# Criss-cross attention on eight cores: the low parts of the own tile, computed by GpSimd or by VectorE

### What does this kernel compute?

```python
x = _L0_conv_ref(x, Wq, bq, Wk, bk, Wv, bv, gamma)   # x: (4, 512, 128, 128) float32

q = einsum('oc,bchw->bohw', Wq, x) + bq    # 64 channels
k = einsum('oc,bchw->bohw', Wk, x) + bk    # 64 channels
v = einsum('oc,bchw->bohw', Wv, x) + bv    # 512 channels
energy_H = einsum('bchw,bciw->bhwi', q, k); diagonal of energy_H = -inf
energy_W = einsum('bchw,bchj->bhwj', q, k)
attn = softmax(concatenate([energy_H, energy_W], -1), -1)
attn_H, attn_W = attn[..., :h], attn[..., h:]
out = einsum('bciw,bhwi->bchw', v, attn_H) + einsum('bchj,bhwj->bchw', v, attn_W)
return gamma[0] * out + x
```

### What does the change do?

The function `own_low` moves from GpSimd's program to VectorE's. GpSimd issued it for group g+2 ahead of `keep_own(g)`; VectorE issues it for group g+4 at the end of turn g, behind its copies of the transposed lines of g+3. Operands, shapes and number (29) stay.

```diff
--- before.py
+++ after.py
@@ -439,12 +439,6 @@
                         nc.gpsimd.tensor_copy(own[half_rows(odd), g.n * PAIRS + pair],
                                               new[half_rows(pair), odd]).then_inc(own_ok, 1)
 
-            def own_low(g):
-
-                pool.wait_ge(own_hi_ok, g.n - NATIVE + 1)
-                nc.gpsimd.tensor_tensor(own_part(t_lo, g), own_tile(g), f32(own_part(t_hi, g)),
-                                        ALU.subtract).then_inc(own_lo_ok, 1)
-
             def xc_low(c, r):
 
                 pool.wait_ge(xch_ok, c.line(r + 1))
@@ -464,10 +458,6 @@
                                         ALU.subtract).then_inc(wv_split, 1)
 
             for g in range(NR):
-                if g + 2 >= NATIVE and row(g + 2):
-
-                    wait(pool, own_ok, g * 4)
-                    own_low(row(g + 2))
                 keep_own(row(g))
 
             pool.wait_ge(own_ok, NR * 4)
@@ -613,6 +603,12 @@
             dve.wait_ge(wsplit, 1)
             nc.vector.tensor_tensor(wqk_lo[:, :, :], wqk[:, :, :], f32(wqk_hi[:, :, :]), ALU.subtract).then_inc(wsplit, 1)
 
+            def own_low(g):
+
+                dve.wait_ge(own_hi_ok, g.n - NATIVE + 1)
+                nc.vector.tensor_tensor(own_part(t_lo, g), own_tile(g), f32(own_part(t_hi, g)),
+                                        ALU.subtract).then_inc(own_lo_ok, 1)
+
             def scale_bias():
 
                 dve.wait_ge(b_in, 2 * 16)
@@ -774,6 +770,8 @@
                 for r in turn.turned_lines() if turn else ():
                     if turn.turned(r) % 2 == 1:
                         keep_turned(turn, r)
+                if g + 4 >= NATIVE and row(g + 4):
+                    own_low(row(g + 4))
                 if g == WV_SPLIT:
                     scale_bias()
                 if g == NR - 1:
```

### What did one profiled run look like?

The page is one execution under the profiler, slowest core; times in us unless marked ns, Lnnn a source line. Parts: engine busy times, 40 slices in busy tenths (PEclk is TensorE's granted clock), DMA queues, the critical chain, the costliest instruction groups (busy, mean ns, idle before and its releaser), DMA issues.

```text
span 506.8 us, 11267 instructions; the slowest of 8 cores (503.8 to 506.8 us)
## 1 busy us (share of the span) xinstructions
PE 477.0 (94%) x3194; PEld 365.0 (72%) x3194; DVE 312.2 (62%) x622; ACT 224.6 (44%) x588; POOL 287.5 (57%) x297
## 2 busy tenths in 40 slices
PE   2799999999999999967999999999999999999997
PEld 1676667676667676625888888888888888888885
DVE  0335555555555555556677777777777777777773
ACT  1445656565656565553344244424442444244410
POOL 1246666666666666383664666466646664666470
PEclk9979999999999999977999999999999999999999
DMA  7998999999999999975285568556855685568222
GB/s 172 310 341 282 295 316 306 324 313 319 312 326 307 300 302 271 331 218 172 83 246 143 158 204 240 147 159 202 241 144 163 201 237 145 167 202 234 99 83 84
DMA packets 26769, 115.29 MB, mean 227 GB/s; under 512 B 3262, under 2 KB 3262, under 8 KB 16606
## 3 DMA queue, kind: packets, MB, share of 16 engines
q1 hardware_dynamic: 26710, 114.57, 73.4%
HBM read 80.94 MB, written 33.55 MB: 226 GB/s over the span
## 4 chain that ended last, share of the span: by engine, by line
PE 82%; ACT 7%; issue 5%; DMA 3%; SPq 1%; DVE 1%; ACTq 0%; DVEq 0%
PE ps_y L971 12%; PE ps_y L973 12%; PE ps_y L972 12%; PE ps_t L927 7%; PE ps_z L919 6%; PE ps_t L961 6%; PE ps_p L905 5%; PE ps_z L946 3%; PE ps_z L944 3%; DMA tiles<-x_rows 3%; PE ps_z L945 3%; ACT probs L524 3%; PE ps_y L859 3%; PE ps_y L858 3%; PE ps_y L860 3%
## 5 line engine op out<-in xcount | busy, mean ns | idle before, releaser
L451 POOL TENSOR_TENSOR x_lo<-tiles,x_hi 128x512 fp32r<-128x512 f32 x64 | 82.5, 1292 | 106.0 <-ACT x_hi L549 105.9
L971 PE MATMUL ps_y<-wv_hi,t_hi 128*128 128x512 f32 x256 | 105.8, 413 | 0.6 <-DVE t_lo L717 0.6
L559 ACT ACTIVATE t_hi<-ps_t 128x512 fp32r<-128x512 f32 x64 | 38.1, 595 | 148.0 <-PE ps_t L961 148.0
L445 POOL TENSOR_TENSOR t_lo<-tiles,t_hi 128x1024 fp32r<-128x1024 f32 x29 | 68.5, 2361 | 60.4 <-ACT t_hi L495 60.4
L973 PE MATMUL ps_y<-wv_hi,t_lo 128*128 128x512 f32 x256 | 100.4, 392 | 0.0
L972 PE MATMUL ps_y<-wv_lo,t_hi 128*128 128x512 f32 x256 | 99.8, 390 | 0.0
L457 POOL TENSOR_TENSOR xb<-tiles,gbv 128x512 f32<-128x512 f32 x64 | 82.5, 1290 | 1.2 <-DVE ost L747 1.2
L747 DVE SCALAR_TENSOR_TENSOR ost<-ps_y,scale,xb 128x512 f32<-128x512 f32 x64 | 48.0, 750 | 45.3 <-PE ps_y L973 43.4
L439 POOL COPY qk_own<-qk_row 64x128 f32<-64x128 f32 x128 | 52.2, 408 | 35.8 <-DVE qk_row L635 23.4
L712 DVE COPY row_lines<-ps_t 128x512 f32<-128x512 f32 x40 | 27.7, 691 | 70.9 <-PE ps_t L927 70.9
L919 PE MATMUL ps_z<-row_lines,joined 128*64 128x512 f32 x256 | 63.8, 620 | 0.0
(11 more groups left out here) (73 smaller groups left out, 831.9 us busy)
## 6 DMA issues: line engine op xcount, KB each, us to landing
tiles<-x_rows SPq DMA_DIRECT2D x31, 1024.0 KB, 9.0
row_sums<-ost SPq DMA_DIRECT2D x64, 256.0 KB, 6.5
tiles<-x_cols SPq DMA_DIRECT2D x16, 1024.0 KB, 9.2
tiles<-row_sums SPq DMA_DIRECT2D x15, 1024.0 KB, 7.8
out<-ost SPq DMA_DIRECT2D x15, 1024.0 KB, 6.0
row_lines<-x_lines SPq DMA_DIRECT2D x15, 512.0 KB, 10.0
row_lines<-x_lines SPq DMA_DIRECT2D x17, 256.0 KB, 9.6
tiles<-x_rows SPq DMA_DIRECT2D x4, 256.0 KB, 8.3
```

Of the source, the lines that this page charges most:

```text
L445: nc.gpsimd.tensor_tensor(own_part(t_lo, g), own_tile(g), f32(own_part(t_hi, g)), ALU.subtract).then_inc(own_lo_ok, 1)
L451: nc.gpsimd.tensor_tensor(x_lo[:, r, :], x_col(c, r), f32(x_hi[:, r, :]), ALU.subtract).then_inc(xcl_ok, 1)
L971: nc.tensor.matmul(bank, t_hi[:, r, l], wv_hi[:, ck, :], start=ck == 0, stop=False)
```

### What were the times without the change?

| what | value |
|---|---|
| time, median of 3 runs (lowest to highest) | 506.41 us (506.34 to 507.11) |
| profiled execution: its own time / span of its slowest core | 508.34 us / 506.8 us |
| busy in that span: PE, DVE, ACT, POOL | 477.0, 312.2, 224.6, 287.5 us |
| from 150 to 200 us (row groups): PE, DVE, ACT, POOL busy | 47.96, 27.69, 29.03, 31.30 us |
| the same stretch: granted clock, DMA share | 1.00, 0.99 |
| low part on GpSimd (L445): number, mean | 29, 2361 ns |

### What was expected?

TensorE, busy nearly all the time in the row groups, was taken as the bound. Added waits of 0.9 us per four groups, 6.2 times, gave 5.6 us, rounded to 5.2; with 506.4 that made 511.6 us, range 509.0 to 514.2.

### What happened to the run time?

New time over old: 1.0157, so slower.

The changed kernel took 514.28 us, the median of five runs (513.22 to 515.41), against 506.41 us before (505.57 to 507.11). The ratio is 1.0157 with a 95% interval of 1.0142 to 1.0172: slower by 7.9 us. The forecast was 511.6 us with a range from 509.0 to 514.2.

The account below looks back on a forecast made before the run.

Parts of the forecast that it names:

- Nothing to gain on GpSimd: Row groups: taking 2.36 us a group off GpSimd gains nothing, since TensorE did not wait for the low part.
- The length of the new instruction: VectorE's new 128x1024 instruction: estimated at 1.2 us, from 693 ns at 128x512.
- Which turns pay: Row groups: two of four, where VectorE's copy is the last, lose time; the other two cost nothing.
- How much each: Groups ending with VectorE's copy: 0.5 us in one, about 0.4 us in the one before; 0.9 us in four.
- The hand-over of 0.25 us from ScalarE to TensorE: Chain's end, from exponentials to TensorE: 0.25 us, giving 159.75 against 159.25.
- The number of turns and the deduction for slack: Of 29 low parts some four lie in the start; 25 groups give 5.6 us, rounded down to 5.2 for unseen slack.
- The way to the other side: Row groups: transfers, 0.99 busy, set the pace; 0.5 us of waiting is made up, time stays 506.4 us; within 0.2%: 0.10.

### Why was the prediction right in its mechanism and wrong in its size?

**The cause.** The change put a subtraction of 1.22 us on VectorE between its last copy of a transposed line and its two reductions that give ScalarE the maxima for the exponentials, which TensorE then transposes. In two of every four turns of the row loop (a turn is one pass, for one group of four lines) the last copy is VectorE's own, this is the longest chain, and TensorE waits for its end. Of the 1.22 us about 0.5 us gets through. In one such turn the exponentials start 1.68 us behind the end of the copy instead of 0.66, which is 1.02 us later; TensorE used to start its transposes 0.72 us behind the last exponential and now starts them 0.26 us behind it, which takes up 0.46 us; 0.56 us is left. That makes about 0.5 us in each of 15 turns, 7.87 us from the first transposes of exponentials to the 31st on one core, and the kernel took 7.9 us more. It is shown from four sides, against a kernel before at 506.78 us: with the same 29 subtractions placed ahead of the copies the kernel took 506.60 us; with GpSimd computing the low parts as before and VectorE doing a subtraction of the same size, whose result nobody uses, behind its copies, 512.78 us; with only the 15 low parts in turns that end with VectorE's own copy moved, 513.11 us; with only the other 14 moved, 506.54 us.

**Nothing to gain on GpSimd: right.** The prediction said that taking 2.36 us a group off GpSimd gains nothing, since TensorE never waited for the low part. With all low parts on VectorE, but ahead of its copies, the ratio to the kernel before was 0.9996.

**The length of the new instruction: right.** It was estimated at 1.2 us from the same subtraction at half the size (693 ns). Duration in the changed kernel, min/median/max in ns:

```profile
L609 DVE TENSOR_TENSOR t_lo<-tiles,t_hi x29: 1214/1215/1218, 30.3 to 213.4; 128x1024 fp32r<-128x1024 f32 x29
```

**Which turns pay: right. How much each: slightly low.** The prediction had 0.5 and 0.4 us in the two turns whose last copy is VectorE's and nothing in the two others, 0.9 us in four. Measured were 0.56, 0.48 and -0.03 for the other two together, 1.01 in four. The missing 0.07 us a turn comes to 1.0 us over 15 turns. The hand-over of 0.25 us from ScalarE to TensorE, which the prediction used without a row for it, measured 0.26.

**The number of turns and the deduction for slack: wrong.** This step failed: "Of 29 low parts some four lie in the start, where TensorE waits for transfers; 25 groups give 6.2 times 0.9, or 5.6 us, rounded down to 5.2 for slack that I don't see." No turn was absorbed in the start. On core 4 the very first of these turns grew from 6.06 to 6.55 us, the full half microsecond: TensorE's one long wait for transfers, 9.0 us, ends at 9.00 us, well ahead of the first transposes of exponentials at 24.59. Fifteen turns at 0.52 us are 7.8 us. The slack taken off was not there either; the steady turns from the third to the 31st alone lengthened by 7.4 us (175.75 to 183.16). Had the prediction counted the 15 turns at its own price of 0.45 us, it would have come to 6.8 us and 513.2; as it was, the result passed the upper end of the range, 514.2 us, by 0.1. So the 2.7 us between the forecast of 5.2 and the 7.9 measured are 1.1 for the turns left out, 0.4 for the slack, 1.0 for the price of a turn and 0.3 for a single turn (next paragraph), less some 0.2 in the other turns: the price of a turn missed as much as the count did.

**One item that was not forecast.** One turn, the eighth, took 7.04 us instead of 6.76 in the changed kernel, 7.03 with the unused subtraction and 7.06 with only 15 low parts moved; the kernel before and the two kernels that lost no time do not have it. It is 0.28 us, once, and it lies between the first reduction and ScalarE's exponentials, which start 0.63 us behind its end instead of 0.35. Why was not tried.

**The way to the other side did not happen.** It was that the transfers, busy 0.99 of the time, set the pace and the waiting is made up before the next tile lands. On core 1 their share from 100 to 150 us fell from 0.98 to 0.93 and their rate from 317 to 302 GB/s, and the turns grew by what reached TensorE from the chain on VectorE. Had the transfers set the pace, the turns would have kept their length.

**Why two profiled spans alone mislead.** In the two profiled executions the median core's span rose from 504.85 to 510.45 us, 5.6 us, and would have seemed to bear the forecast out. But the profiled execution before took 508.34 us, 1.9 above its kernel's median, while over all executions the cores' spans rose by 7.5 us on average, from 503.3 to 510.8. Part of the difference is the clock. On core 4, in the 25 us from the 31st transposes on, the granted clock was 0.73 before and 0.86 after, and from those transposes to the end it needed 291.5 us before and 289.6 after. With the low parts ahead of the copies, or with only the 14 others moved, it needed 291.0; with the unused subtraction 289.3, and with only the 15 moved 289.2. So this small gain goes with the longer turns. Averaged over cores and executions, the granted clock was 0.991 in the three kernels that lost time and 0.988 to 0.989 in the others. Why it is higher there was not tried. In the start, too, a core can lose some three microseconds, and the slowest of eight sets the time. On cores 6 and 1 of the changed kernel, from 14 to 32 us (in this view: the stretch, its length, busy us and number of instructions of PE, PEld, DVE, ACT and POOL, granted clock, DMA share, GB/s):

```profile
14.00:32.00 18.00, 15.34 (x110) 11.56 (x110) 6.58 (x16) 7.28 (x16) 3.19 (x8) 0.81 0.98 310
```

```profile
14.00:32.00 18.00, 15.72 (x139) 12.36 (x138) 8.63 (x20) 9.07 (x22) 4.74 (x12) 1.00 1.00 329
```

Core 6, at a granted clock of 0.81 there, reached its second transposes of exponentials at 33.13 us and ended at 513.6; core 1, at 1.00, reached them at 30.01 and ended at 509.1. Turns counted on equal stretches at an equal granted clock are free of that.

### What carries over to other kernels?

An instruction that moves to an engine with idle time is free only if that idle time lies where the instruction is put. Put it ahead of the wait that makes the engine idle, not behind it: the same 29 instructions cost 7.9 us behind the copy and nothing measurable ahead of it. When such a cost repeats, count every turn in which the chain is the last to end, the first ones too, and take nothing off for slack unless a row shows it.

### What did the runs show of the hardware?

VectorE's subtraction with both inputs in SBUF and GpSimd's work hold each other up; the one that starts second waits. First VectorE ahead of GpSimd. Timeline of the kernel with the additional VectorE instruction, GpSimd computing the low parts; then the durations of GpSimd's low part over that run (min/median/max, ns).

```profile
159.54 1.22 DVE L781 TENSOR_TENSOR wv_hi<-wv_lo 128x1024 fp32r<-128x1024 f32 x1
...
159.62 3.35 POOL L446 TENSOR_TENSOR t_lo<-tiles,t_hi 128x1024 fp32r<-128x1024 f32 x1 [1.01 <-ACT t_hi L496]
...
167.36 2.36 POOL L446 TENSOR_TENSOR t_lo<-tiles,t_hi 128x1024 fp32r<-128x1024 f32 x1 [2.42 <-ACT t_hi L496]
```

```profile
L446 POOL TENSOR_TENSOR t_lo<-tiles,t_hi x29: 2343/2366/3362, 22.2 to 206.3; 128x1024 fp32r<-128x1024 f32 x29
```

GpSimd's low part started at 159.62, just behind VectorE's instruction (159.54 to 160.76), and took 3.35 us instead of 2.36: 1.0 us more, close to the 1.14 us that VectorE still had to run. At 167.36, with no such VectorE instruction beside it, it took 2.36. On this core 14 of GpSimd's low parts started while VectorE's subtraction ran, some 0.1 or some 0.6 us into it, and every one of them ended 2.21 to 2.22 us behind VectorE's end: they did almost nothing until VectorE was done. With the low parts on VectorE ahead of its copies it is GpSimd's small copies that are hit, as the durations in that kernel show (min/median/max, ns; first GpSimd's, then VectorE's):

```profile
L439 POOL COPY qk_own<-qk_row x128: 391/408/1472, 18.4 to 215.4; 64x128 f32<-64x128 f32 x128
```

```profile
L609 DVE TENSOR_TENSOR t_lo<-tiles,t_hi x29: 1215/1216/1348, 23.2 to 202.1; 128x1024 fp32r<-128x1024 f32 x29
```

A copy of 408 ns took up to 1472, while VectorE's instruction kept its 1216 in the median. The one of 1348 started at 126.62, 0.03 us behind a copy of GpSimd's. The other order shows in full once, on core 4 of the kernel in which GpSimd kept 14 low parts and VectorE had 15:

```profile
29.62 2.35 POOL L455 TENSOR_TENSOR t_lo<-tiles,t_hi 128x1024 fp32r<-128x1024 f32 x1 [4.53 <-ACT t_hi L504]
29.84 3.21 DVE L628 TENSOR_TENSOR t_lo<-tiles,t_hi 128x1024 fp32r<-128x1024 f32 x1
...
34.66 0.41 PE L924 MATMUL ps_p<-ident,probs 128*128 128x128 f32 x2 [2.41 <-ACT probs L533]
```

GpSimd started first and kept its 2.35 us; VectorE's subtraction took 3.21 us instead of 1.22, and ended 1.08 us behind GpSimd's. The Trainium skill, page "SBUF — State Buffer", section "Who interferes with whom", says that a VectorE instruction with two SBUF inputs contends with a GpSimd instruction that reads SBUF, that the ports the two share are an exclusive lock, and that the order of issue decides who blocks. The traces agree in both orders: 1.0 us more for GpSimd, 2.0 us more for VectorE.

Where GpSimd was the one held up, none of it reached the end, since GpSimd had time to spare: with the low parts on VectorE ahead of its copies the kernel took 506.60 us. Where VectorE was held up, TensorE stood idle for 2.41 us ahead of the next transposes, and this core, which had also lost time to a granted clock of 0.81 from 14 to 32 us, was the slowest of that execution, 515.3 us of span. Of the 120 low parts that VectorE computed on the eight cores of that execution this was the only one to be held so.
